# Macaron layer: two output projection tiles ahead of the transposes, and the first residual ahead of the low part

## What was changed

In stage C, TensorE's step now projects tiles 0 and 1 ahead of the transposes of the chunk before and tiles 2 and 3 behind them; it was tile 0 ahead and 1, 2 and 3 behind. VectorE's step now does the residual and the statistics of tiles 0 and 1 ahead of the low part; both pairs stood behind it.

```diff
                 if prev2:
                     ffn.dve_collect(dve, c - 2, 1, x2[parity], parity, young(4))
                     ffn.dve_logits(dve, c - 2, parity)
+                if here:
+                    residual(c, 0, parity, prev, prev2)
+                    stats(c, 0, parity)
                 if prev:
                     ln.dve_low(dve, c - 1)
                 if here:
-                    for p in range(2):
-                        residual(c, p, parity, prev, prev2)
-                        stats(c, p, parity)
+                    residual(c, 1, parity, prev, prev2)
+                    stats(c, 1, parity)
                     ln.dve_aggregate(dve, c, not prev)
...
                 if here:
-                    project_out(c, parity, prev, (0,))
+                    project_out(c, parity, prev, (0, 1))
                 if prev:
                     ln.pe_transpose(pe, c - 1, ident)
                 if here:
-                    project_out(c, parity, prev, (1, 2, 3))
+                    project_out(c, parity, prev, (2, 3))
```

## What the kernel has to compute

```python
x = x + 0.5 * ffn(layernorm(x))
x = x + attn(layernorm(x))          # 16 heads of 16, causal; ends in out @ out_proj_weight.T
x = x + 0.5 * ffn(layernorm(x))

def ffn(x):                         # the expert share of a token: its two largest gates, normalised
    scores = softmax(x @ W_gate)    # 7 columns
    w = top_k(scores, 2); w = w / w.sum(-1)
    # both of a token's experts use the same W_expert, every token fits in
    return x @ W_shared.T + w.sum(-1) * (x @ W_expert.T) + bias
```

## Baseline

| What | Before |
|---|---|
| median of three runs | 1295.15 us |
| profiled execution, its own time | 1291.33 us |
| its span | 1289.6 us |
| mean granted TensorE clock | 0.973 |
| TensorE matmuls busy, whole span | 1227.2 us (95%) |
| TensorE busy, 1150 to 1250 us (stage C) | 24.84, 24.89, 25.00 and 24.96 of each 25 us |
| VectorE in the same four stretches | 18.14, 19.98, 19.40, 20.31 us |
| ScalarE | 17.13, 15.55, 17.73, 15.94 us |
| GpSimd | 18.38, 21.03, 19.86, 21.05 us |

### Its profile

One profiled execution on the slowest core, in us unless ns is written; L12 is line 12 of the kernel. 1 busy time (PEld: TensorE's weight loads), 2 busy tenths in 40 slices (PEclk: granted clock), 3 DMA queues, 4 the chain that ended last, 5 costly groups with the idle time before them and its releaser, 6 DMA issues. The chain is left out here.

```text
span 1289.6 us, 36687 instructions
## 1 busy us (share of the span) xinstructions
PE 1227.2 (95%) x9331; PEld 828.2 (64%) x9331; DVE 1106.0 (86%) x3904; ACT 920.7 (71%) x1858; POOL 434.9 (34%) x843
## 2 busy tenths in 40 slices
PE   5999999997999999999999999999999997699997
PEld 4999999974455555555555555555555553699996
DVE  5788888878999999999999999999999994477776
ACT  4666666632878888878878888888887887356664
POOL 4333333302223222222222222222322222468783
PEclk9999999985999999999999999999999999699999
DMA  3566666865445646645644645654654663557752
GB/s 118 190 233 232 232 232 233 247 211 118 76 85 108 106 83 100 110 86 97 105 87 101 105 90 96 110 91 89 110 98 84 109 103 112 169 176 205 205 164 82
DMA packets 121853, 173.74 MB, mean 135 GB/s; under 512 B 44012, under 2 KB 71788, under 8 KB 121804
## 3 DMA queue, kind: packets, MB, share of 16 engines
q1 hardware_dynamic: 121816, 173.30, 56.1%
HBM read 96.08 MB, written 76.02 MB: 133 GB/s over the span
## 5 line engine op out<-in xcount | busy, mean ns | idle before, releaser
L456 DVE CUSTOM_DVE_ANT_0 junk<-banks,mask 128x768 bf16<-128x768 f32 (+7 forms) x1036 | 727.0, 753 | 5.3 <-issue 4.9
L1142 ACT ACTIVATE b_probs<-banks 128x512 f32<-128x512 f32 x1152 | 597.7, 610 | 133.3 <-PE banks L1247 129.2
L1266 PE MATMUL banks<-b_probs,b_vx 128*32 128x512 f32 (+3 forms) x3072 | 308.2, 496 | 4.3 <-ACT b_o L1127 1.9
L1247 PE MATMUL banks<-qs,ks 50*128 50x512 f32 (+3 forms) x1056 | 308.4, 390 | 0.8 <-ACT b_probs L1142 0.4
L449 PE MATMUL banks<-ks,qs 48*128 48x512 f32 (+3 forms) x1056 | 281.9, 388 | 13.2 <-DVE pm L456 11.1
L449 PEld LDWEIGHTS banks<-ks,qs 48*128 48x128 f32 x1056 | 170.8, 190 | 152.8 <-DVE pm L456 126.0
L166 POOL TENSOR_TENSOR hold_pool<-zero 128x1 f32<-128x1 f32 x192 | 37.2, 194 | 587.1 <-ACT b_probs L1142 452.2
L1247 PEld LDWEIGHTS banks<-qs,ks 50*128 50x128 f32 x1056 | 166.5, 187 | 27.1 <-ACT b_probs L1142 20.8
L1102 POOL TENSOR_SCALAR_AFFINE_SELECT b_probs<-b_probs 128x512 f32<-128x512 f32 x256 | 158.3, 636 | 0.0
L1247 PE MATMUL banks<-b_qs,b_ks 50*128 50x512 f32 (+2 forms) x480 | 142.7, 387 | 0.2
L1266 PEld LDWEIGHTS banks<-b_probs,b_vx 128*32 128x32 f32 x3072 | 70.6, 108 | 109.1 <-issue 83.4
(11 more groups left out here) (145 smaller groups left out, 1967.1 us busy)
## 6 DMA issues: line engine op xcount, KB each, us to landing
scr_qk<-a_qk SPq DMA_DIRECT2D x64, 512.0 KB, 3.3
qs<-scr_qk SPq DMA_DIRECT2D x132, 128.0 KB, 4.3
ks<-scr_qk SPq DMA_DIRECT2D x132, 128.0 KB, 4.8
scr_o<-b_o SPq DMA_DIRECT2D x64, 256.0 KB, 2.4
b_qs<-scr_qk SPq DMA_DIRECT2D x66, 128.0 KB, 3.9
b_ks<-scr_qk SPq DMA_DIRECT2D x66, 128.0 KB, 4.3
scr_x<-a_x SPq DMA_DIRECT2D x16, 512.0 KB, 2.7
scr_v<-a_v SPq DMA_DIRECT2D x16, 512.0 KB, 4.1
```

Source lines behind the costliest of these rows:

```text
L456: ins = dve.tensor_tensor_reduce(self.junk[:, u % 2, off:off + w], pair[:, off:off + w], self.mask[:, 2 * BANK - w:2 * BANK], 1.0, 0.0, AL ...
L1142: act.activation(probs[:, PROB_BUF[s], h, :], score_bank(g, t, last)[:], ACT.Exp).then_inc(p_ready, 1)
L1247: done = pe.matmul(score_bank(g, t, last)[:, off:off + w], ks[g.buf][head_rows(h, SROWS_M), h // 2, j * P:(j + 1) * P], qs[g.buf][head_row ...
L1266: last = pe.matmul(o_bank[2 * D * h:2 * D * (h + 1), col:col + w], vx[g.buf][:, j, h, :], probs[:, PROB_BUF[src], h, off:off + w], start=( ...
```

## Timing with the edit

Run time stayed within half a per cent, up by 0.42%.

The changed kernel takes 1299.13 us (median of 20 runs, 1294.13 to 1305.57) against 1292.8 us of the kernel before (20 runs beside it). The ratio is 1.0042, with a 95% interval of 1.0025 to 1.0059: slower by 0.4%, some 5.4 us.

What follows compares the result with a forecast made beforehand. The prediction took TensorE, almost always busy in the last stage, as the bound. A new cost of 0.4 us less 0.18 removed, over 15 steps, made it 3.3 us slower: 1298.5 us, range 1292.5 to 1304.5.

Steps and rivals of the forecast that it cites:

- The gain is bounded by the transposes' wait: TensorE, last stage: its wait for normalised tiles, 0.18 us a step, is all the change can win in steady steps.
- The low part moves behind a residual and statistics: VectorE: the first residual (0.68 us) and statistics (about 0.75) go first; low part starts about 1265.9 instead of 1264.79.
- The new cost: TensorE ahead of the first expert tile: a new wait of 0.3 to 0.4 us, cost put at 0.4 a step.
- the idle time ahead of the low part: VectorE: the residual and statistics can begin when the logits are done, at 1264.46, instead of this idle time.
- the 0.2 us: TensorE at the low part: it needs some 0.2 us after the low part is ready before it uses it.
- the loop: ScalarE and GpSimd, close behind TensorE: normalise, copy of transposes, scaling, GpSimd's sums, which wait 1.8 us a step.
- gives some of the rest of the gain back: ScalarE's copy of the transposes, heading the ScalarE and GpSimd cycle, is held back some 0.4 us, returning some gain.
- net of 0.22 us a step: Last stage, each step: new cost 0.4 us against 0.18 removed, so 0.22 us slower.
- Fifteen steps: Last stage: the number of steps taken to pay 0.22 us each, 3.3 us slower in all.
- 1298.5 us: Whole kernel: the predicted time, 3.3 us slower, range 1292.5 to 1304.5 us.
- About 1309 us: Clearly slower case: 0.7 us later transposes and 0.3 us low-part wait enter all 15 steps, 0.95 us each.

## Review

### Why the prediction was right in its direction and wrong in its terms

The main cause: in the changed kernel VectorE makes the low part of the transposed chunk only after a residual and its statistics, and TensorE, which takes its matmuls in the written order, waits for it at the first expert tile of every chunk, 0.68 us on average (1.03 and 0.32 in turn). The wait of the transposes that the change removes was 0.17 to 0.19 us. The step of stage C went from 10.14 to 10.66 us, and the kernel from 1292.8 to 1299.13 us, ratio 1.0042 (1.0025 to 1.0059).

- *The gain is bounded by the transposes' wait, 0.18 us a step.* Right as a bound, but the tile by itself won none of it. With TensorE's order alone changed, the kernel took 1292.84 us, ratio 0.9987 (0.9957 to 1.0016), a step 10.23 us against 10.14, and the transposes still waited 0.26 us a step. In the changed kernel that wait is gone, but TensorE waits elsewhere.
- *The low part moves behind a residual and statistics, and TensorE waits for it anew.* Right as a mechanism. With VectorE's order alone changed the ratio is 1.0106; with the statistics put back behind the low part it is 0.999 (0.9966 to 1.0014).
- *The new cost is 0.3 to 0.4 us, put at 0.4.* This is the term that was mis-sized: TensorE's wait for the low part is 0.68 us. Two things were missed.

  First, the path on VectorE. The forecast let the residual begin as soon as the logits are done, in place of the idle time ahead of the low part, and let TensorE begin 0.2 us after the low part's end. But VectorE stands idle for 0.38 to 0.39 us between the logits and the residual in every step from 1150 to 1265 us, so the idle time is not filled; it moves (what holds the residual back was not tried). None of the rows that the forecast names shows the 0.2 us, and in the changed kernel TensorE's last matmul of the low part begins 0.05 us after that part's end (1230.01 to 1230.06). From the end of the logits to the first matmul behind the low part it takes 3.33 to 3.34 us in every one of these steps. In the step of the old trace on which the forecast laid the new order, TensorE came to that matmul after 2.82 us (1264.46 to 1267.28), so even there the wait is 0.52, by this estimate, and not 0.3 to 0.4.

  Second, the loop. The forecast kept the logits' own time in place. But the late low part makes the next transposes late, these make ScalarE's copy late (it waits 8.1 us for them in 115 us, 1.0 before) and its scaling behind it, then GpSimd's sums and reciprocal, ScalarE's normalise and the tile behind it, for which VectorE's logits wait; and so the next low part begins late too. With GpSimd's work on the attention output's low part cut to an eighth, the changed kernel's step fell from 10.66 to 10.17 us and its ratio to 0.9974, while the same cut gave the kernel before only 0.17 us. In the changed kernel with that cut the path from the logits is 3.34 us as well; it is the logits that end 0.49 us earlier against TensorE's work. So of the step's net loss of 0.52 us, 0.20 stays with the loop shortened, and 0.32 is what the loop adds.
- *The loop over ScalarE and GpSimd gives some of the rest of the gain back.* The forecast named the loop, and then gave it no more than a part of the 0.4 us, where the loop adds 0.32 us to the step's loss. Its net of 0.22 us a step is less than half of the measured 0.52.
- *Fifteen steps.* Too many, by these two traces. Their steps between 1158 and 1265 us hold all of the difference of the spans, 5.2 us in ten; before and after these the two traces keep level.
- *1298.5 us.* The measured 1299.13 is close, but by errors that cancel: the net per step too small, the steps too many, and a start from 1295.15, where 20 runs put the kernel before at 1292.8. As a difference, 3.3 us were forecast, and 5.4 by the ratio or 6.3 by the medians were measured.
- *About 1309 us if the full 0.7 us of the later transposes and the 0.3 us wait for the low part both enter each step, put at 0.95 us together (0.7 and 0.3 are 1.0).* This did not come. The later transposes cost next to nothing by themselves: with TensorE's order alone a step takes 10.23 us against 10.14.

### What to carry to other kernels

In a pipeline over several engines, laying a new order over one old step prices only the first lateness; follow the late result once around, through every engine, to the instruction that was moved, and see whether it starts later the next time. Before an instruction is moved ahead on a shared in-order engine, ask what is then behind it and who waits for that: here the move was to use 0.33 us of VectorE's idle time, 0.39 us of idle time stood ahead of the moved residual instead, and TensorE lost 0.68. Idle time ahead of an instruction is not free for another one until a run shows it. Here a step that alternated between 10.3 and 11.0 us went with a delay that came round the loop: with the loop shortened the alternation was gone.

### What the runs showed of the hardware

A tiny VectorE operation with both inputs in SBUF stood still beside GpSimd. In every second step of the changed kernel `c_ffn_den`, 128x4, takes 0.82 to 1.02 us where it takes 0.17 to 0.19 in the others, and one of the long ones ends, at 1243.48, as GpSimd's operation `c_ol` does, at 1243.47:

```profile
1232.33 0.17 DVE L1411 TENSOR_TENSOR c_ffn_den<-c_ffn_top 128x4 f32<-128x4 f32 x1
...
1242.64 0.84 DVE L1411 TENSOR_TENSOR c_ffn_den<-c_ffn_top 128x4 f32<-128x4 f32 x1
```

```profile
1240.91 2.56 POOL L1534 TENSOR_TENSOR c_ol<-on,c_oh 128x512 fp32r<-128x512 f32 x2
```

In the kernel before it is 0.17 to 0.21 us in every step from 1158 us on, and with that GpSimd work cut short in the changed kernel it is 0.17 us in every step from 1155 us on. The Trainium skill, page "SBUF — State Buffer", section "Who interferes with whom", says that a VectorE instruction with two SBUF inputs contends with a GpSimd instruction that reads SBUF, that the port pair which the two share is an exclusive lock, and that the order of issue decides which of them blocks; this case's trace agrees, with the 0.84 us. By this trace it is no cause of the loss: behind it VectorE still waits 0.74 us for ScalarE, at 1226.54 as at 1247.85, so the 0.67 us are taken out of idle time.
